# Attention on one core: negated maximum in one operation, values copied by ScalarE, expert search begun in a wait

## The chip, the cores and the metric

The kernel is one program on 1 core of a Trainium2 chip. The metric is the device time of one execution in microseconds. The kernel before ran three times: 809.0 us median, 808.64 to 810.63. The core's engines run their own instruction streams and meet only at semaphores: TensorE (PE in the profile, its weight loads PEld) multiplies and transposes into PSUM, VectorE (DVE) and ScalarE (ACT) work on PSUM and on the on-chip memory SBUF, GpSimd (POOL) works on SBUF and starts the scatters, SyncE (SP) starts most transfers.

## The reference, cut to what matters

Two layers on `x` of shape (8, 512, 128). The first is a state-space layer, and it is not touched. The second is a small transformer block: attention over the first axis (8 tokens per sequence, 512 sequences), and a mixture of 8 experts of which each token uses one.

```python
qkv = x @ Wqkv.T + bqkv                      # D = 128, 4 heads of 32
scores = einsum('bhqd,bhkd->bhqk', q, k) / sqrt(32)
att = softmax(scores, axis=-1)               # exp(s - max) / sum
o = einsum('bhqk,bhkd->bhqd', att, v);  mha = o @ Wo.T + bo
y = layer_norm(x + mha, g1, be1)
idx = argmax(y @ Wg.T, axis=-1)              # the first expert with the largest logit
z = layer_norm(y + expert[idx](y), g2, be2)  # expert e: relu(y @ W1[e] + b1[e]) @ W2[e] + b2[e]
```

For each token the kernel also needs the rank of the token among those of its expert, so that all tokens of one expert lie together when they are scattered to memory.

## The kernel before, in words

`build` runs `build_mamba` (the first layer), then `build_ffn`, which calls `build_attention` and `build_moe`. The change is in `build_attention` alone.

Attention works on NQ = 16 blocks of T = 256 tokens (G = 2 tiles of 128). A block holds 32 whole sequences, so its scores are computed as 128x128 products, and a mask matmul (line 1523) that adds a large negative number wherever query and key are of different sequences is part of each score. The loop `steps` (line 1171) runs 19 times on every engine. In step i four phases of four blocks lie side by side: `first` is block i's scores, maximum, exponentials and probability transposes; `second` is block i-1's attention output, output projection, residual add, statistics and normalisation; `third` is block i-2's expert logits; `fourth` is block i-3's ranks, places and scatter. The order of instructions on each engine is written out by hand in the functions `step`, and each engine keeps that order; there is no planner.

What the parts do, and where:

- TensorE (from line 1493): scores (1523, 1529), transposes of the next block's x (1498), attention output of the block before (1561), next q and k (1506), transposes of the normalised output `on` (1569), first half of the probability transposes (1575), output projection (1580), second half (1586), transposes of y (1591), next values (1514), ranks (1536 to 1540), logits (1610). The next values, the logits and the ranks share one PSUM tensor, `pV`, of one bank.
- VectorE (from line 1336): maximum of the scores `mx` (1399), negation `nmx` (1402), reciprocal of the softmax sums `rin` (1407), `on` (1410), copy `oT` (1414), `expert_of` of block i-2 (1346 to 1356, five operations on at most 16 values a partition: maximum of the logits `mxl`, comparison `eq`, candidates `cand`, their minimum `idx`, and the one-hot `oh`), residual add `ro` (1420), copy of half of the probabilities `prT` (1425), statistics (1429 to 1435), copy of the next values `v` (1389), copy of the logits `lg` (1444), `ranks_of` and `place_of` of block i-3 (1365 to 1384), normalisation `yn` (1455).
- ScalarE (from line 1281): copy `xT` (1286), eight exponentials with `nmx` as bias (1307), copies `qT`, `kT` (1291, 1292), `yT` (1315), the other half of `prT` (1319), a column of token numbers (1323).
- GpSimd (from line 1237): `rs` (1245), two operations that finish y (1247, 1252), the staged residual (1257), the next block's x plus a constant (1263), two indirect scatters (1273).

Every small operation of the search waits for the one before it by a semaphore. The copy of the values waits for their matmuls (`s_v`) and, from the second step on, stands behind the wait for the logits (`s_l`), since both read `pV`, which TensorE writes until then.

Of the kernel before, what the change touches and what calls it, by code (L numbers as in the profile page):

```python
# [5 lines left out]
ALU = mybir.AluOpType  # L6
ACT = mybir.ActivationFunctionType
AX = mybir.AxisListType
# [3 lines left out]
P = 128  # L12
# [886 lines left out]
def wait_if(eng, s, i, per, c):  # L899

    if isinstance(i, int) and i * per + c <= 0:
        return
    eng.wait_ge(s, i * per + c)
# [120 lines left out]
def build_attention(nc, shared, aw, x1_d, E, W1, b1, W2, b2, ysort_d, CAP, NT):  # L1024
# [9 lines left out]
    G = 2  # L1034
    U = 4
    NQ = NG // G
    S = 8
    TT = P // S
    HD = HEAD
    NH = DM // HD  # L1040
    SCALE = ATTENTION_SCALE
    T = G * P
# [16 lines left out]
    with ExitStack() as ctx:  # L1059
        def sb(name, shape, dt=F32):  # L1060
            return ctx.enter_context(nc.sbuf_tensor(name, shape, dt))

        def ps(name, shape, dt=F32):
            return ctx.enter_context(nc.psum_tensor(name, shape, dt))

        def sem(name):
            return ctx.enter_context(nc.semaphore(name))
# [4 lines left out]
        qT = sb("a_qT", [P, T])  # L1072
        kT = sb("a_kT", [P, T])
        v = sb("a_v", [P, 2, G, NH, C])
        mx = sb("a_mx", [P, NH, G])
        nmx = sb("a_nmx", [P, NH, G])
        pr = sb("a_pr", [P, NH, T])
        prT = sb("a_prT", [P, NH, T])
# [37 lines left out]
        pV = ps("a_pV", [P, 512])  # L1116
# [9 lines left out]
        s_v = sem("a_v_ready")  # L1126
        s_vc = sem("a_v_copied")
        s_sc = sem("a_scores_ready")
        s_mx = sem("a_max_ready")
        s_nm = sem("a_max_negated")  # L1130
        s_ex = sem("a_exp_ready")
        s_pt = sem("a_probs_transposed")
# [2 lines left out]
        s_o = sem("a_o_ready")  # L1135
# [16 lines left out]
        s_l = sem("a_logits_ready")  # L1152
# [16 lines left out]
        def is_last(i):  # L1169
            return isinstance(i, int) and i >= NQ - 1  # L1170

        def steps(eng, step):

            for i in range(NQ + 3):
                step(i, i % U, i // U, i < NQ, 1 <= i < NQ + 1, 2 <= i < NQ + 2, i >= 3)
# [5 lines left out]
        def scattered(q):  # L1181

            return 16 * G * q
# [97 lines left out]
        @block.scalar  # L1281
        def _(act):
            def x_copy(i):
                act.wait_ge(s_xt, i + 1)
                wait_if(act, s_v, i, 1, 0)
                nc.scalar.copy(xT[:], pA[:, 0]).then_inc(s_xtc, 1)

            def qk_copy(i):
                act.wait_ge(s_qk, i + 1)
                wait_if(act, s_sc, i, 1, 0)  # L1290
                nc.scalar.activation(qT[:], pA[:, 0], ACT.Identity, bias=bqs[:, 0:1], scale=SCALE).then_inc(s_qkc, 1)
                nc.scalar.activation(kT[:], pA[:, 1], ACT.Identity, bias=bq[:, 1:2]).then_inc(s_qkc, 1)

            x_copy(0)
            qk_copy(0)

            def step(i, k, q, first, second, third, fourth):
                ahead = first and not is_last(i)
                if ahead:
                    x_copy(i + 1)  # L1300
                if first:
                    act.wait_ge(s_nm, i + 1)
                    wait_if(act, s_pt, i, 1, 0)
                    for hd in range(NH):
                        for g in range(G):
                            c = slice(g * P, (g + 1) * P)
                            ex = nc.scalar.activation(pr[:, hd, c], pS[:, hd, 0, c], ACT.Exp, bias=nmx[:, hd, g:g + 1])  # L1307
                        if hd % 2:
                            ex.then_inc(s_ex, 1)
                if ahead:  # L1310
                    qk_copy(i + 1)
                if third:
                    act.wait_ge(s_yt, i - 1)
                    wait_if(act, s_l, i, 1, -2)
                    nc.scalar.copy(yT[:], pB[:, 0:T]).then_inc(s_ytc, 1)
                if first:
                    act.wait_ge(s_pt, i + 1)
                    wait_if(act, s_o, i, 1, 0)
                    nc.scalar.copy(prT[:, 0:2], pS[:, 0:2, 1]).then_inc(s_pta, 1)
                if third:  # L1320
                    if i >= 6:
                        act.wait_ge(s_sc4[(k + 2) % U], scattered(q - (k < 2)))
                    nc.scalar.copy(yst[:, (k + 2) % U, :, 2 * DM:2 * DM + 1],
                                   tok[:, bass.ds((i - 2) * G, G)].unsqueeze(2)).then_inc(s_ys, 1)

            steps(act, step)
            act.wait_ge(s_row, 1)
            zero_padding(act, mybir.EngineType.Activation, E // 2)
            act.wait_ge(s_eid, 1)
            es = shared["two_pairs"](eid_i, 0, mybir.EngineType.Activation, E - 1)  # L1330
            act.wait_ge(s_ew, 16 * shared["NEW"])
            for m in range(2):
                shared["load_w1"](act, m, es[2 * m:2 * m + 2])

        @block.vector
        def _(dve):
# [5 lines left out]
            def expert_of(i, k):  # L1342

                n = 4 * (i - 2)
                dve.wait_ge(s_lc, i - 1)
                nc.vector.tensor_reduce(mxl[:], lg[:, k], AX.X, ALU.max).then_inc(s_r3, 1)
                dve.wait_ge(s_r3, n + 1)
                nc.vector.tensor_tensor(eq[:], lg[:, k], mxl[:].unsqueeze(2).to_broadcast([P, G, E]),
                                        ALU.is_equal).then_inc(s_r3, 1)
                dve.wait_ge(s_r3, n + 2)  # L1350
                nc.vector.scalar_tensor_tensor(cand[:], eq[:], -float(E), iot8[:].unsqueeze(1).to_broadcast([P, G, E]),
                                               ALU.mult, ALU.add).then_inc(s_r3, 1)
                dve.wait_ge(s_r3, n + 3)
                nc.vector.tensor_reduce(idx[:, k], cand[:], AX.X, ALU.min).then_inc(s_r3, 1)
                dve.wait_ge(s_r3, n + 4)
                nc.vector.tensor_tensor(oh[:, k], iot0[:].unsqueeze(1).to_broadcast([P, G, E]),
                                        idx[:, k].unsqueeze(2).to_broadcast([P, G, E]), ALU.is_equal).then_inc(s_oh, 1)
# [25 lines left out]
                    dve.wait_ge(s_sc4[(k + 1) % U], scattered(q - (k < 3)))  # L1383
                nc.vector.tensor_copy(pidx[:, (k + 1) % U], pos[:]).then_inc(s_pos, 1)

            def v_copy(i, k):
                dve.wait_ge(s_v, i + 1)
                wait_if(dve, s_o, i, 1, -1)
                nc.vector.tensor_copy(v[:, k, :, :, 0:HD],
                                      pV[:, 0:T].rearrange("p (g h d) -> p g h d", g=G, h=NH)).then_inc(s_vc, 1)  # L1390

            v_copy(0, 0)

            def step(i, k, q, first, second, third, fourth):
                if first:

                    dve.wait_ge(s_sc, i + 1)
                    view = pS[:, :, 0].rearrange("p h (g k) -> p h g k", g=G)
                    nc.vector.tensor_reduce(mx[:], view, AX.X, ALU.max).then_inc(s_mx, 1)
                    dve.wait_ge(s_mx, i + 1)  # L1400
                    wait_if(dve, s_ex, i, 2, 0)
                    nc.vector.tensor_scalar(nmx[:], mx[:], -1.0, None, ALU.mult).then_inc(s_nm, 1)  # L1402
                if second:

                    dve.wait_ge(s_o, i)
                    o3 = pO[:, 0:G * NH * C].rearrange("p (g d) -> p g d", d=C)
                    nc.vector.reciprocal(rin[:], o3[:, :, HD]).then_inc(s_rin, 1)
                    dve.wait_ge(s_rin, i)
                    wait_if(dve, s_ot, i, 1, -1)
                    nc.vector.tensor_tensor(on[:].rearrange("p g (h d) -> p (g h) d", h=NH), o3[:, :, 0:HD],  # L1410
                                            rin[:].unsqueeze(2).to_broadcast([P, G * NH, HD]), ALU.mult).then_inc(s_on, 1)
                    dve.wait_ge(s_ot, i)
                    wait_if(dve, s_po, i, 1, -1)
                    nc.vector.tensor_copy(oT[:], pO[:, 0:T]).then_inc(s_otc, 1)
                if 3 <= i < NQ + 2:
                    expert_of(i - 1, (k + 1) % 2)
                if second:
                    dve.wait_ge(s_po, i)
                    dve.wait_ge(s_xb, i)
# [18 lines left out]
                    place_of(i, k, q)  # L1438
                if third:
                    dve.wait_ge(s_l, i - 1)  # L1440
                if first and not is_last(i):
                    v_copy(i + 1, 1 - k % 2)
                if third:
                    nc.vector.tensor_copy(lg[:, k % 2],
                                          pV[:, T:T + G * E].rearrange("p (g e) -> p g e", g=G)).then_inc(s_lc, 1)
                if i == NQ + 1:
                    expert_of(i, k % 2)
                if fourth and i != NQ + 1:
                    ranks_of(i)
                    place_of(i, k, q)  # L1450
                if second:
                    dve.wait_ge(s_rs, i)
                    wait_if(dve, s_ym, i, 1, -1)
                    for t in range(G):
                        nc.vector.tensor_scalar(yn[:, t], ro[:, t], mv[:, t, 0:1], rs[:, t:t + 1], ALU.subtract,
                                                ALU.mult).then_inc(s_yn, 1)

            steps(dve, step)

            step_c = [0]  # L1460
# [533 lines left out]
```

## Time and profile before

| | |
|---|---|
| runs, median (lowest to highest) | 809.0 us (808.64 to 810.63) |
| the profiled execution | 808.74 us, its span 807.0 us |
| TensorE matmul, busy | 616.9 us, 76% |
| VectorE, busy | 676.3 us, 84% |
| ScalarE, busy | 428.0 us, 53% |
| GpSimd, busy | 641.2 us, 79% |

The span is the time from the first to the last instruction in the trace; the execution's own time is a little longer. Busy shares are means over stages of different kinds. A row of the timeline gives start, duration, engine, line, operation, output and inputs by name, shapes and count, and in brackets the idle time of that engine before it with the instruction that ended it. A TensorE row joins several matmuls of one line; its duration includes the drain of the last one, so the next row may begin before it ends. In the same way a VectorE instruction that waits for nothing starts some 0.08 us before the one ahead of it has ended.

### The profile page before, as it was taken

To read this page: it belongs to the slowest core of one execution; us is meant where nothing else is said; L and a number is where in the kernel's file an instruction comes from. 1 tells how busy PE (TensorE), PEld (TensorE's weight loads), DVE (VectorE), ACT (ScalarE), POOL (GpSimd) and SP (SyncE) were. 2 spreads that over 40 slices of the span, in tenths; PEclk is the share of its full clock that TensorE was granted. 3 is DMA by queue.
4 is the path that set the end of the run, shared out by engine and by line. 5 is a ranking of instruction groups with operands and counts; after the bars stand their busy time and mean duration, and the time that the engine had idled before them with its cause. 6 is when DMAs were issued, how large, how long until landed. Compare 5 with 4: busy or idle time off the path is not lost. (4 is left out here: it accounts for less than half of the span.)

```text
span 807.0 us, 12226 instructions
## 1 busy us (share of the span) xinstructions
PE 616.9 (76%) x2800; PEld 369.1 (46%) x2800; DVE 676.3 (84%) x1375; ACT 428.0 (53%) x910; POOL 641.2 (79%) x437
## 2 busy tenths in 40 slices
PE   2587788798698797798797767769989984399980
PEld 1232333432433432432442423247777774388980
DVE  4598999999999999999999999936888887177774
ACT  1657358367367458457457444325545450267761
POOL 2859999899899899899899899813566677148887
PEclk9979899899899899899899889989999995699995
DMA  6324444354254244354344343041222321767730
GB/s 185 123 115 160 156 155 148 119 169 157 107 169 159 104 169 159 106 167 159 117 156 159 127 155 122 13 79 54 74 67 82 111 94 46 242 207 233 246 133 22
DMA packets 60069, 107.44 MB, mean 133 GB/s; under 512 B 12824, under 2 KB 34534, under 8 KB 60018
## 3 DMA queue, kind: packets, MB, share of 16 engines
q1 hardware_dynamic: 56018, 98.63, 37.2%
q0 software_dynamic: 2784, 6.37, 2.3%
q10 hardware_dynamic: 1216, 1.87, 0.7%
q8 instruction: 20, 0.33, 0.2%
q14 instruction: 31, 0.25, 0.1%
HBM read 82.83 MB, written 11.57 MB: 117 GB/s over the span
## 5 line engine op out<-in xcount | busy, mean ns | idle before, releaser
L378 POOL TENSOR_TENSOR hc<-hb,cR 128x1024 f32<-128x1024 f32 x127 | 297.4, 2358 | 24.0 <-DVE hb L700 23.0
L821 PE MATMUL pY<-hc,ident 128*128 128x512 f32 x508 | 251.1, 628 | 50.9 <-POOL hc L378 38.7
L501 ACT ACTIVATE pA<-delta,aneg 128x512 f32 (+1 forms) x256 | 173.9, 689 | 169.5 <-DVE hb L700 164.8
L821 PEld LDWEIGHTS pY<-hc,ident 128*128 128x128 f32 x508 | 95.3, 197 | 199.2 <-issue 117.3
L700 DVE TENSOR_TENSOR_SCAN hb<-pA,bt 128x512 f32<-128x512 f32 x144 | 167.7, 1199 | 0.3 <-ACT pA L501 0.3
L700 DVE TENSOR_TENSOR_SCAN hb<-pA,btp 128x512 f32<-128x512 f32 x112 | 134.5, 1207 | 10.5 <-ACT pA L501 9.3
L363 POOL TENSOR_TENSOR btp<-dtu,bR 128x1024 f32<-128x1024 f32 x56 | 132.2, 2361 | 4.6 <-DVE dtu L615 4.6
L688 DVE TENSOR_TENSOR bt<-pU,bR 128x1024 f32<-128x1024 f32 x72 | 86.1, 1195 | 1.2 <-ACT pU L462 1.2
L778 PE MATMUL pre<-xnT,wtap 128*128 (+1 forms) x128 | 61.2, 625 | 3.2 <-DVE delta L628 2.1
L1307 ACT ACTIVATE a_pr<-a_pS,a_nmx 128x128 f32<-128x128 f32 x128 | 34.8, 383 | 33.8 <-DVE a_nmx L1402 33.8
L1842 ACT ACTIVATE m_hT<-m_pH,m_w1s 128x128 f32<-128x128 f32 x156 | 42.7, 381 | 12.2 <-PE m_pH L1881 12.0
L624 DVE SCALAR_TENSOR_TENSOR pre<-sq,pre 128x1024 f32<-128x1024 f32 x32 | 39.2, 1224 | 11.7 <-ACT sq L481 11.1
L1750 POOL DMA_INDIRECT out<-m_fo,m_orow x39 | 39.2, 1005 | 10.5 <-issue 9.9
L809 PE MATMUL pre<-xall,ident 128*128 (+1 forms) x60 | 17.8, 394 | 37.1 <-DVE delta L628 36.4
L778 PEld LDWEIGHTS pre<-xnT,wtap 128*128 128x128 f32 x128 | 25.5, 201 | 35.9 <-issue 35.9
L1891 PE MATMUL m_pO<-w,m_hT 128*128 x312 | 38.9, 278 | 3.5 <-ACT m_hT L1842 1.8
L1881 PE MATMUL m_pH<-m_yT,m_w1s 128*128 128x128 f32 x312 | 40.6, 286 | 0.0
L1245 POOL TENSOR_TENSOR a_rs<-a_ve,a_mhalf 128x2 f32<-128x2 f32 x16 | 11.5, 720 | 35.6 <-DVE a_ve L1435 35.6
L1881 PEld LDWEIGHTS m_pH<-m_yT,m_w1s 128*128 128x128 f32 x312 | 39.1, 204 | 0.0
L1273 POOL DMA_INDIRECT ysort<-a_yst,a_pidx x32 | 32.4, 1011 | 8.4 <-issue 8.1
L1891 PEld LDWEIGHTS m_pO<-w,m_hT 128*128 128x128 f32 x312 | 36.5, 192 | 4.8 <-issue 4.8
L1740 POOL TENSOR_TENSOR m_rs<-m_ve,m_mhalf 128x4 f32<-128x4 f32 x21 | 22.5, 1073 | 20.0 <-DVE m_ve L1778 19.7
(218 smaller groups left out, 1067.9 us busy)
## 6 DMA issues: line engine op xcount, KB each, us to landing
bR<-bc_rows SPq DMA_DIRECT2D x64, 512.0 KB, 4.7
cR<-bc_rows SPq DMA_DIRECT2D x64, 512.0 KB, 3.9
m_w1s<-w1x SPq DMA_DIRECT2D x35, 322.0 KB, 3.3
m_rows<-ysort SPq DMA_DIRECT2D x39, 130.0 KB, 2.9
x_grouped<-a_xg SPq DMA_DIRECT2D x64, 32.0 KB, 1.9
w1x<-in_L_ffn_W SPq DMA_DIRECT2D x8, 256.0 KB, 3.3
w<-in_L_ffn_W SPq DMA_DIRECT2D x8, 256.0 KB, 3.9
a_xg<-x_grouped SPq DMA_DIRECT2D x14, 128.0 KB, 2.1
```

Of the source, the lines that this page charges most:

```text
L363: nc.gpsimd.tensor_tensor(btp[:, k % 2], dtu[:], bR[:, n // 2 % RQ, n % 2].unsqueeze(1).to_broadcast([P, H, L]), ALU.mult).then_inc(s_pb, 1)
L378: nc.gpsimd.tensor_tensor(hc[:, n % HCB], hb[:, n % 4], cR[:, n // 2 % RQ, n % 2].unsqueeze(1).to_broadcast([P, H, L]), ALU.mult).then_inc ...
L501: nc.scalar.activation(pA[:, h], at(delta, i, off=h * L), ACT.Exp, scale=aneg[:, h, n:n + 1]).then_inc(s_a, 1)
L624: nc.vector.scalar_tensor_tensor(pre[:], sq[:, k], quad[k][1], pre[:], ALU.add, ALU.mult).then_inc(s_qa, 1)
L688: nc.vector.tensor_tensor(bt[:, k % BTB], pU[:], bR[:, n // 2 % RQ, n % 2].unsqueeze(1).to_broadcast([P, H, L]), ALU.mult).then_inc(s_db, 1)
L700: nc.vector.tensor_tensor_scan(hb[:, n % 4, h], pA[:, h], b_of[:, h], 0.0, ALU.mult, ALU.add).then_inc(s_h, 1)
L778: mm = nc.tensor.matmul(pre[:, h], wtap[:, k, h * P:(h + 1) * P], tokens(i, k), start=(k == 0), stop=(k == KC - 1))
L821: mm = nc.tensor.matmul(pY[:, h], ident[:], hc[:, n % HCB, h], start=(n == 0), stop=(n == N - 1))
L1750: nc.gpsimd.indirect_dma_start(out=out_rows, out_offset=bass.IndirectOffsetOnAxis(ap=orow[:, q, k:k + 1], axis=0), in_=fo[:, q, k], in_off ...
L1842: nc.scalar.activation(hT[:, n % 2, k, b], pH[n % 2][:, k, b * P:(b + 1) * P], ACT.Relu, bias=w1s[:, n % LQ, k, DF + b:DF + b + 1]).then_i ...
L1881: mm = nc.tensor.matmul(pH[n % 2][:, k, b * P:(b + 1) * P], w1s[:, n % LQ, k, b * P:(b + 1) * P], yT[:, n % 2, k], start=True, stop=True)
L1891: mm = nc.tensor.matmul(pO[n % 2][:, k * DM:(k + 1) * DM], hT[:, n % 2, k, b], w2[:, bass.ds(e, 1), b * DM:(b + 1) * DM].rearrange("p o d ...
```

## The change

It has three parts. The maximum is computed with `negate=True` straight into `nmx`; `mx`, its semaphore and the separate multiplication go. The copy of the values moves from VectorE (`tensor_copy`) to ScalarE (`copy`), where it stands last in the step, behind a wait for the logits; VectorE now waits for that copy (`s_vc`) before it copies the logits. And `expert_of` is split: its first two operations (`mxl`, `eq`) run ahead of VectorE's wait for the transposes of `on`, the other three (`number_of`) stay behind `oT`.

```diff
-        mx = sb("a_mx", [P, NH, G])
-        s_mx = sem("a_max_ready")
@@ ScalarE
+            def v_copy(i, k):
+                act.wait_ge(s_v, i + 1)
+                wait_if(act, s_o, i, 1, -1)
+                nc.scalar.copy(v[:, k, :, :, 0:HD], pV[:, 0:T].rearrange("p (g h d) -> p g h d", g=G, h=NH)).then_inc(s_vc, 1)
+
             x_copy(0)
             qk_copy(0)
+            v_copy(0, 0)
...
                     nc.scalar.copy(yst[:, (k + 2) % U, :, 2 * DM:2 * DM + 1],
                                    tok[:, bass.ds((i - 2) * G, G)].unsqueeze(2)).then_inc(s_ys, 1)
+                if ahead:
+                    if third:
+                        act.wait_ge(s_l, i - 1)
+                    v_copy(i + 1, 1 - k % 2)
@@ VectorE
                 nc.vector.tensor_tensor(eq[:], lg[:, k], mxl[:].unsqueeze(2).to_broadcast([P, G, E]),
                                         ALU.is_equal).then_inc(s_r3, 1)
+
+            def number_of(i, k):
+
+                n = 4 * (i - 2)
                 dve.wait_ge(s_r3, n + 2)
...
-            def v_copy(i, k):
-                dve.wait_ge(s_v, i + 1)
-                wait_if(dve, s_o, i, 1, -1)
-                nc.vector.tensor_copy(v[:, k, :, :, 0:HD],
-                                      pV[:, 0:T].rearrange("p (g h d) -> p g h d", g=G, h=NH)).then_inc(s_vc, 1)
-
-            v_copy(0, 0)
...
-                    nc.vector.tensor_reduce(mx[:], view, AX.X, ALU.max).then_inc(s_mx, 1)
-                    dve.wait_ge(s_mx, i + 1)
                     wait_if(dve, s_ex, i, 2, 0)
-                    nc.vector.tensor_scalar(nmx[:], mx[:], -1.0, None, ALU.mult).then_inc(s_nm, 1)
+                    nc.vector.tensor_reduce(nmx[:], view, AX.X, ALU.max, negate=True).then_inc(s_nm, 1)
...
                                             rin[:].unsqueeze(2).to_broadcast([P, G * NH, HD]), ALU.mult).then_inc(s_on, 1)
+                if 3 <= i < NQ + 2:
+                    expert_of(i - 1, (k + 1) % 2)
+                if second:
                     dve.wait_ge(s_ot, i)
                     wait_if(dve, s_po, i, 1, -1)
                     nc.vector.tensor_copy(oT[:], pO[:, 0:T]).then_inc(s_otc, 1)
                 if 3 <= i < NQ + 2:
-                    expert_of(i - 1, (k + 1) % 2)
+                    number_of(i - 1, (k + 1) % 2)
...
                 if third:
                     dve.wait_ge(s_l, i - 1)
-                if first and not is_last(i):
-                    v_copy(i + 1, 1 - k % 2)
-                if third:
+                    if first and not is_last(i):
+                        dve.wait_ge(s_vc, i + 2)
                     nc.vector.tensor_copy(lg[:, k % 2],
                                           pV[:, T:T + G * E].rearrange("p (g e) -> p g e", g=G)).then_inc(s_lc, 1)
```

## Rows read from the trace of the kernel before

**Rows 1.** Windows, one step: length, then busy us (count) per engine, clock, DMA share, GB/s.
```profile
586.01:594.35 8.34, 7.62 (x73) 6.44 (x73) 7.08 (x28) 4.23 (x14) 5.62 (x7) 1.00 0.39 111
```

**Rows 2.** Waits from 569 to 653 us (ten steps): us in total, times, longest.
```profile
ACT a_pr L1307 <- DVE a_nmx L1402: 22.4, 10, 2.5
```

**Rows 3.** Timeline of the step from 586.01, in order of time.
```profile
586.01 1.22 DVE L1399 TENSOR_REDUCE a_mx<-a_pS 128x8 f32<-128x1024 f32 x1
586.69 1.11 PE L1506 MATMUL a_pA<-a_xT,a_wT 128*128 128x256 f32 x4
586.98 0.72 POOL L1252 TENSOR_TENSOR a_yst<-a_ym,a_be1b 128x256 f32<-128x256 f32 x1
587.26 0.47 DVE L1402 TENSOR_SCALAR a_nmx<-a_mx 128x8 f32<-128x8 f32 x1
587.65 0.19 DVE L1407 RECIPROCAL a_rin<-a_pO 128x8 f32<-128x8 f32 x1
587.66 0.72 POOL L1257 TENSOR_TENSOR a_yst<-a_xb,a_dbe 128x256 f32<-128x256 f32 x1
587.77 2.18 ACT L1307 ACTIVATE a_pr<-a_pS,a_nmx 128x128 f32<-128x128 f32 x8 [2.21 <-DVE a_nmx L1402]
587.87 0.42 DVE L1410 TENSOR_TENSOR a_on<-a_pO,a_rin 128x256 f32<-128x256 f32 x1
588.35 0.44 PE L1569 MATMUL a_pO<-ident,a_on 128*128 128x128 f32 x2 [0.55 <-DVE a_on L1410]
588.47 0.75 POOL L1263 TENSOR_TENSOR a_xb<-a_xg,a_cstb 128x256 f32<-128x256 f32 x1
588.83 0.42 DVE L1414 COPY a_oT<-a_pO 128x256 f32<-128x256 f32 x1 [0.53 <-PE a_pO L1569]
589.45 0.61 PE L1580 MATMUL a_pO<-a_wT,a_oT 128*128 128x128 f32 x4
589.78 0.52 ACT L1291 ACTIVATE a_qT<-a_pA,a_bqs 128x256 f32<-128x256 f32 x1
590.11 0.41 DVE L1420 TENSOR_TENSOR a_ro<-a_pO,a_xb 128x256 f32<-128x256 f32 x1
590.90 0.37 ACT L1315 COPY a_yT<-a_pB 128x256 f32<-128x256 f32 x1 [0.23 <-PE a_pB L1591]
591.33 0.61 PE L1610 MATMUL a_pV<-a_wgT,a_yT 128*128 128x8 f32 x4
591.65 0.21 ACT L1323 COPY a_yst<-token_rows 128x2 f32<-128x2 f32 x1
592.32 0.42 DVE L1389 COPY a_v<-a_pV 128x256 f32<-128x256 f32 x1
592.66 0.16 DVE L1444 COPY a_lg<-a_pV 128x16 f32<-128x16 f32 x1
593.52 0.37 ACT L1286 COPY a_xT<-a_pA 128x256 f32<-128x256 f32 x1 [1.66 <-PE a_pA L1498]
```

**Rows 4.** Timeline of TensorE in an early step.
```profile
547.18 1.11 PE L1506 MATMUL a_pA<-a_xT,a_wT 128*128 128x256 f32 x4
548.12 0.41 PE L1569 MATMUL a_pO<-ident,a_on 128*128 128x128 f32 x2
```

**Rows 5.** Timeline: the maximum of block 3 and of block 15.
```profile
560.99 1.22 DVE L1399 TENSOR_REDUCE a_mx<-a_pS 128x8 f32<-128x1024 f32 x1
...
661.32 1.21 DVE L1399 TENSOR_REDUCE a_mx<-a_pS 128x8 f32<-128x1024 f32 x1
```

**Rows 6.** Timeline: the negation in the first step.
```profile
540.04 0.17 DVE L1402 TENSOR_SCALAR a_nmx<-a_mx 128x8 f32<-128x8 f32 x1
```

**Rows 7.** Timeline of the tail: eq and the GpSimd additions around it.
```profile
671.98 0.73 POOL L1257 TENSOR_TENSOR a_yst<-a_xb,a_dbe 128x256 f32<-128x256 f32 x1
672.34 0.40 DVE L1348 TENSOR_TENSOR a_eq<-a_lg,a_mxl 128x16 f32<-128x16 f32 x1
672.79 0.77 POOL L1263 TENSOR_TENSOR a_xb<-a_xg,a_cstb 128x256 f32<-128x256 f32 x1
```

**Rows 8.** Page, part 2: TensorE's granted clock in tenths, 40 slices of the span.
```profile
PEclk9979899899899899899899889989999995699995
```

More of the change, by code:

```diff
@@ L1447, in step @@
                     expert_of(i, k % 2)
+                    number_of(i, k % 2)
                 if fourth and i != NQ + 1:
```

## The prediction

> **What bounds the kernel now.** The program is three stages in a row: the state-space layers up to about 530 us, attention from there to about 690 us, the experts behind it. The change lies in attention, so I read that stage alone: first its busy time and clock by window, then the waits, then one steady step in order of time. The window [rows 1] shows one step: 8.34 us, of which TensorE is busy 7.62 and VectorE 7.08, ScalarE only 4.23 and GpSimd 5.62, with TensorE's clock granted in full (the 2.4 GHz level). No engine is full, and two are near it, so the question is which wait closes the ring. The waits [rows 2] name it: over ten steps ScalarE's exponentials sit 22.4 us behind the negated maximum.
>
> The step in order of time [rows 3] shows the ring. I count from the start of the maximum, 586.01, which is the start of a step on VectorE: maximum at 0, negation at 1.25, reciprocal at 1.64, the exponentials at 1.76, transposes of the normalised output at 2.34, copy oT at 2.82, output projection at 3.44, residual add ro at 4.10, copy of the values at 6.31, copy of the logits at 6.65, and the next maximum at 8.34 (the end of the window). VectorE waits in it only once for long, 0.53 us ahead of oT; everything else runs one after the other. So the bound is VectorE's program order with two round trips through TensorE in it. TensorE is second: between its q/k matmuls (0.68) and the transposes at 2.34 lie 1.66 us, 0.55 of them idle. The same pair stood 0.94 us apart in an early step [rows 4]. TensorE's own round therefore closes in 8.34 - (1.66 - 0.94) = 7.62 us.
>
> The maxima start at 560.99 for block 3 and at 661.32 for block 15 [rows 5]: 12 steps in 100.33 us, 8.36 us each, which is the step above.
>
> **Part 1: negation inside the maximum.** One VectorE instruction and one semaphore step go, nothing is added. Between negation and reciprocal lie 0.39 us (587.26 to 587.65); the new maximum's 1.22 us end at 1.22, ScalarE follows a VectorE end by 0.04 (587.73 to 587.77), so the exponentials start at 1.26 in place of 1.76: 0.50 earlier. The reciprocal waits for nothing of the maximum, and consecutive VectorE instructions overlap by some 0.08, so it starts at about 1.14 in place of 1.64, also 0.50 earlier. Both branches that lead to the probability transposes (by the exponentials, and by the output projection that stands ahead of their second half on TensorE) move by the same 0.50, thus so do the copies prT and all behind them. Why so much for an operation on 8 values: it took 0.17 us in the first step [rows 6], but 0.47 in the steady ones, and there it ends at 587.73, 0.03 us after GpSimd's addition (586.98 + 0.72) [rows 3]. The tail has a row of the same kind, eq, 0.40 us long and ended 0.03 after the addition beside it [rows 7]. So these small operations sit out GpSimd's addition, and the removed one was such.
>
> No row shows a maximum with negation. Bounds: it costs nothing (the same 1,024 values are read once and 8 written), or as much as a second pass, another 1.22 us (the nearest row is the maximum itself). I take nothing, since the sign concerns 8 results or the same stream. A gain is excluded: the values read stay the same. The Trainium skill (Vector Engine (DVE) Microarchitecture Reference, section 2.3 The handlers used by existing operations) describes the sign flip as a constant set up for the instruction; by it the price is zero, and no run here has shown it yet.
>
> **Part 2: the copy of the values goes to ScalarE.** VectorE loses 0.34 us between start and start (592.32 to 592.66) and gains a wait ahead of the logits copy. ScalarE gains one copy; its own 128x256 copy from PSUM took 0.37 us (590.90) [rows 3]. It can begin when the logits are written (591.33 + 0.61 = 591.94) and ScalarE is free (591.65 + 0.21 = 591.86): at 591.97, ended 592.34, logits copy at 592.37. That is 0.29 earlier than 592.66, at TensorE's old timing. Bounds: 0.29 to 0.34 if the copy takes 0.37; about 0.14 if it takes 0.52 like the biased copies (589.78); and nothing, if ScalarE comes late to it. Queued behind it on ScalarE is the next x copy, which waits for its transposes until 593.52 anyway, so 1.15 us of cover hide the added copy; behind VectorE's wait stand the rank operations, the normalisation and the next maximum, all in the ring. Their 1.69 us (592.66 to the window's end at 594.35) stay.
>
> **Part 3: the search begins in the wait for the transposes.** Two of five small operations (maximum of logits, eq) move into the 0.53 us ahead of oT. Nothing is added. I value this at zero: with part 1 done, oT starts at 2.32 and the residual add cannot start before the output projection is written, 3.44 - 0.50 + 0.61 + 0.03 = 3.58; in the old order its five predecessors would have finished for 3.60. The bounds are -0.02 and, if the moved eq is held by GpSimd, a loss (below). Within the plan: eq would start at 1.9; GpSimd's addition runs from 1.65 to 2.37 (587.66), so eq ends near 2.40 and oT starts at 2.33 instead of 2.32. The third search operation then meets the addition of 588.47 to 589.22 and ends at 3.24; the last two, an estimated 0.2 us each (reciprocal to the operation behind it: 587.65 to 587.87), end at 3.65, and the residual add starts at 3.58 still.
>
> The Trainium skill (GPSIMD Engine Reference, section 8. Key points) says that GpSimd shares its SBUF interfaces with VectorE and that they contend for operations with two SBUF inputs or in a two-port mode. By it exactly the moved operations are at risk and the removed one was; the trace agrees with both halves (0.47 against 0.17 us; eq 0.40).
>
> **The sum.** VectorE's ring: 8.34 - 0.50 - 0.29 = 7.55. TensorE's ring: 7.62. The longer one counts: 7.62, or 0.72 us less a step, 8.6 us over 12 steps. The steps around: block 0 has no GpSimd work beside it and gains 0.17 + 0.04 = 0.2; block 1 waits for TensorE's attention output and gains nothing; block 2 gains the 0.50 less what TensorE's order lets through, 0.45; block 15 gains part 1's 0.50, and blocks 16 on nothing. Together 8.6 + 1.15 = 9.8 us. The profiled execution took 808.74 us (span 807.0), so 798.9; the median of the runs is 0.26 higher, and I forecast 799.2. All that stands behind attention hangs on VectorE's tile lists and moves along.
>
> **Rivals.**
> *ScalarE's copy gives nothing.* If the wait for it ends where the removed copy ended, only part 1 stays: 8.34 - 0.50 = 7.84, and 12 x 0.50 + 1.15 = 7.2 us, time 801.8. For it: ScalarE has four things to do between 590.9 and 591.9 and every one hangs on TensorE. Against: ScalarE was free 0.08 us before the logits came. Chance 0.20.
> *The moved eq is held over two additions.* GpSimd's additions stand 0.09 us apart (588.38 to 588.47). If eq did not get through between them, it would end at 3.24 and oT start at 3.16 in place of 2.32: 0.84 more on the whole ring, 7.62 + 0.84 = 8.46, 0.12 above today. 12 x 0.12 = 1.4, plus 0.34 in block 15 and some 0.8 in block 16, less 0.65 at the start: 1.9 us longer, 810.9. From a hold of 0.72 on the step is no faster. Against: the eq of the tail got through 0.05 us before the next addition began [rows 7]. Chance 0.05.
> *The negated maximum takes a second pass* (the other side). Place: the head of the ring. From 0.72 us more the steady step gains nothing; with 1.22 more it is 7.62 + 1.22 = 8.84, 0.50 above today: 6.0 us over 12 steps, 1.0 in block 0, 0.8 in block 2, 0.7 in block 15, in sum 8.5 longer, 817.5. For it speaks only that no row shows the operation. Chance 0.04.
> *The clock.* The granted clock by slices of 20.2 us [rows 8] is at 9 tenths or more in the loop, near half in the two slices from 666 us on (attention's tail and the hand-over to the experts), and near half again in the last. Where exactly it falls and rises may not move along with the work; matmuls that change to the other level may then cost or give back an estimated 1 to 2 us (an estimate: a step's TensorE work is 7.6 us at the full level, and some tenth or fifth of that may meet the other level). This widens the range, and with leftover cases (a step of 7.55 or of 7.7) it gets 0.09. The forecast keeps 0.62.
>
> **How the numbers follow.** The forecast's own range is 797.2 to 801.0 (steps of 7.55 to 7.70, the clock's 1 us). The range for 8 in 10 reaches over the first rival with its 1 to 2 us: 797.0 to 804.0. What a measurement of this kernel tells from no change is 0.3%, 2.4 us; faster means below 806.6. Forecast, first rival and the clock's case lie there: 0.91. Same is the held eq: 0.05. Slower is the second pass: 0.04.
>
> **What would show it.** The steady distance between two maxima should be 7.6 us; the maximum still 1.22; the exponentials 0.04 behind it; TensorE's wait ahead of the normalised output's transposes close to zero; a ScalarE copy a_v of 0.37 us that ends where VectorE's logits copy begins; eq lengthened to 0.4 to 0.5 and cand likewise, without a later residual add. Wrong would be: steps at 7.8 or above with VectorE waiting for a_v (first rival), oT more than 2.5 us behind the maximum (second), a maximum above 1.3 us (third), or a tail behind block 15 that gives back what the loop gained.

## The result, and the profile after

The changed kernel takes 802.61 us (median of 4 runs, 801.98 to 802.84), the kernel before 809.15 in the runs beside it; the ratio is 0.9909, 95% interval 0.9893 to 0.9925. The profiled execution took 801.98 us with a span of 800.2, 6.8 us less than before. Forecast were 799.2 and a range of 797.0 to 804.0: the direction and the range held, and the gain was about two thirds of the 9.8 us expected. The ratios here and below are given with their 95% intervals and are not the bare quotients of the medians.

The timeline of the changed kernel, a steady step from 583.60, answers to [rows 3]:

```profile
583.60 1.22 DVE L1404 TENSOR_REDUCE a_nmx<-a_pS 128x8 f32<-128x1024 f32 x1
584.45 1.11 PE L1511 MATMUL a_pA<-a_xT,a_wT 128*128 128x256 f32 x4
584.73 0.20 DVE L1409 RECIPROCAL a_rin<-a_pO 128x8 f32<-128x8 f32 x1
584.85 2.17 ACT L1311 ACTIVATE a_pr<-a_pS,a_nmx 128x128 f32<-128x128 f32 x8 [1.53 <-DVE a_nmx L1404]
585.25 0.73 POOL L1255 TENSOR_TENSOR a_yst<-a_xb,a_dbe 128x256 f32<-128x256 f32 x1
585.44 0.44 PE L1574 MATMUL a_pO<-ident,a_on 128*128 128x128 f32 x2
585.31 0.16 DVE L1354 TENSOR_REDUCE a_mxl<-a_lg 128x2 f32<-128x16 f32 x1
585.50 0.51 DVE L1356 TENSOR_TENSOR a_eq<-a_lg,a_mxl 128x16 f32<-128x16 f32 x1
585.93 0.41 DVE L1419 COPY a_oT<-a_pO 128x256 f32<-128x256 f32 x1
586.05 0.74 POOL L1261 TENSOR_TENSOR a_xb<-a_xg,a_cstb 128x256 f32<-128x256 f32 x1
586.26 0.57 DVE L1363 SCALAR_TENSOR_TENSOR a_cand<-a_eq,a_iota 128x16 f32<-128x16 f32 x1
587.18 0.42 DVE L1425 TENSOR_TENSOR a_ro<-a_pO,a_xb 128x256 f32<-128x256 f32 x1
589.06 0.37 ACT L1295 COPY a_v<-a_pV 128x256 f32<-128x256 f32 x1
589.30 0.17 DVE L1440 TENSOR_SCALAR a_ve<-a_mv 128x2 f32<-128x2 f32 x1
589.54 0.17 DVE L1448 COPY a_lg<-a_pV 128x16 f32<-128x16 f32 x1
591.26 1.22 DVE L1404 TENSOR_REDUCE a_nmx<-a_pS 128x8 f32<-128x1024 f32 x1
```

From maximum to maximum it is 7.66 us, 8.34 before. The exponentials stand 1.25 behind the maximum's start (1.76 before), the residual add at 3.58 (4.10), the logits copy at 5.94 (6.65). The idle time in brackets ahead of the transposes at 585.44 is gone. The comparison `eq` lasts 0.51 and ends at 586.01, 0.03 after GpSimd's addition (585.25 + 0.73), and `cand` ends 0.04 after the next; oT starts at 2.33 all the same. The other moved operation, `mxl`, took 0.16 inside the same addition (585.31) and was not held, though the prediction counted both as at risk.

The window of that step, and the wait of ScalarE over ten steps from 569 us, as before (columns as in [rows 1, 2]):

```profile
583.60:591.26 7.66, 7.50 (x74) 6.44 (x73) 6.92 (x26) 4.60 (x15) 5.62 (x7) 1.00 0.40 118
```
```profile
ACT a_pr L1311 <- DVE a_nmx L1404: 15.6, 10, 1.9
```

To see where the rest went I cut both spans at three instructions of VectorE: the maxima of blocks 0, 3 and 15, and the first operation on the padding rows, which opens the tile lists. All numbers are differences of starts from the timelines, in us; what lies behind the padding rows ends with the span, which is read to a tenth. The two ends of the tail, before (the first is in [rows 5]) and after:

```profile
685.22 0.17 DVE L1472 TENSOR_TENSOR a_pad<-expert_row,tokens_so_far 128x8 f32<-128x8 f32 x1
...
652.59 1.22 DVE L1404 TENSOR_REDUCE a_nmx<-a_pS 128x8 f32<-128x1024 f32 x1
...
677.92 0.17 DVE L1477 TENSOR_TENSOR a_pad<-expert_row,tokens_so_far 128x8 f32<-128x8 f32 x1
```

| | to block 0 | blocks 0 to 3 | 3 to 15 (12 steps) | tail: 15 to padding rows | rest | span |
|---|---|---|---|---|---|---|
| before | 538.78 | 22.21 | 100.33 | 23.90 | 121.78 | 807.0 |
| after | 538.56 | 21.50 | 92.53 | 25.33 | 122.28 | 800.2 |
| gain | 0.22 | 0.71 | 7.80 | -1.43 | -0.50 | 6.8 |

The loop gave 7.8 us. The tail, for which a gain of 0.5 was forecast, got 1.4 longer. One group of matmuls shows how: block 15's attention output. (The trace counts a matmul of this size twice: line 1561 issues 8, and the row has x16.) First before, then after, from the timelines, and under each windows around it:

```profile
663.65 0.44 PE L1569 MATMUL a_pO<-ident,a_on 128*128 128x128 f32 x2 [1.66 <-DVE a_on L1410]
...
668.39 1.97 PE L1561 MATMUL a_pO<-a_v,a_prT 128*128 128x33 f32 x16
...
670.40 0.21 DVE L1407 RECIPROCAL a_rin<-a_pO 128x8 f32<-128x8 f32 x1
...
664.60:667.60 3.00, 2.95 (x19) 2.80 (x17) 1.72 (x7) 0.76 (x4) 2.02 (x2) 0.50 0.15 54
668.20:670.90 2.70, 2.16 (x19) 2.05 (x18) 2.37 (x14) 0.23 (x2) 1.12 (x2) 1.00 0.00 0
668.00:672.00 4.00, 3.01 (x22) 2.50 (x22) 2.86 (x16) 0.43 (x2) 2.14 (x4) 0.90 0.00 0
```
```profile
654.44 0.69 PE L1574 MATMUL a_pO<-ident,a_on 128*128 128x128 f32 x2 [1.00 <-DVE a_on L1412]
...
659.63 3.60 PE L1566 MATMUL a_pO<-a_v,a_prT 128*128 128x33 f32 x16
...
663.27 0.21 DVE L1409 RECIPROCAL a_rin<-a_pO 128x8 f32<-128x8 f32 x1 [1.49 <-PE a_pO L1566]
...
659.00:663.00 4.00, 4.00 (x20) 4.00 (x20) 2.03 (x12) 0.28 (x2) 1.78 (x3) 0.50 0.06 20
654.20:664.00 9.80, 8.45 (x42) 7.86 (x42) 6.00 (x26) 2.78 (x11) 6.30 (x9) 0.50 0.08 28
```

The same 16 matmuls take 1.97 us with the clock granted in full, and 3.60 with 0.50 (the 1.2 GHz level), and the reciprocal stands behind them: 2.01 us from their start to its own before, 3.64 after, 1.63 more. The rest of the tail's 1.43 is small: from the maximum to these matmuls 7.07 before and 7.04 after, from the reciprocal to the padding rows 14.82 and 14.65. So the 0.50 that the negation should have given block 15 isn't there either. The level fell about 3 us behind the maximum before (after the transposes of 663.65, which took 0.44) and 1.3 us behind it after (the same transposes took 0.69, at half level). Before, it then stood at the full level once more, for some 3.4 us, over these very matmuls; after, it stayed at 0.50.

### The profile page after: what moved, and what is told of

Read it like the earlier page. It is cut to its first block and busy times, and to the rows that moved or that the text cites. A ratio compares the mean times of both kernels' runs of the same rounds, so it can differ in the third digit from the quotient of the medians.

```text
span 800.2 us, 12223 instructions
## 1 busy us (share of the span) xinstructions
PE 616.9 (77%) x2800; PEld 371.4 (46%) x2800; DVE 671.2 (84%) x1343; ACT 433.7 (54%) x926; POOL 640.8 (80%) x437
## 5 line engine op out<-in xcount | busy, mean ns | idle before, releaser
L1311 ACT ACTIVATE a_pr<-a_pS,a_nmx 128x128 f32<-128x128 f32 x128 | 34.8, 383 | 23.9 <-DVE a_nmx L1404 23.9
L778 PEld LDWEIGHTS pre<-xnT,wtap 128*128 128x128 f32 x128 | 25.5, 201 | 35.8 <-issue 35.8
L1745 POOL TENSOR_TENSOR m_rs<-m_ve,m_mhalf 128x4 f32<-128x4 f32 x21 | 22.5, 1074 | 20.0 <-DVE m_ve L1783 20.0
```

The lines of the kernel that those rows point to most:

```text
L778: mm = nc.tensor.matmul(pre[:, h], wtap[:, k, h * P:(h + 1) * P], tokens(i, k), start=(k == 0), stop=(k == KC - 1))
```

## The experiments

All ratios are against runs of the kernel before on the same chip; the table behind the last one has the stages of each kernel but the two with extra maxima, which stand in the text. Stages come from one profiled execution of each kernel.

**Only the negation.** The kernel before with this edit alone:

```diff
-    nc.vector.tensor_reduce(mx[:], view, AX.X, ALU.max).then_inc(s_mx, 1)
-    dve.wait_ge(s_mx, i + 1)
     wait_if(dve, s_ex, i, 2, 0)
-    nc.vector.tensor_scalar(nmx[:], mx[:], -1.0, None, ALU.mult).then_inc(s_nm, 1)
+    nc.vector.tensor_reduce(nmx[:], view, AX.X, ALU.max, negate=True).then_inc(s_nm, 1)
```

> The kernel before with the negation inside the maximum and nothing else. By the accounting of the prediction the head of the ring shortens by 0.50 us: steady distance between two maxima 7.84 us (8.34 before), 12 steps give 6.0 us, some 1.1 more in the first blocks. What the tail behind block 15 does is open: if it keeps the 23.9 us it had before (last maximum to the first operation on the padding rows), the time is 801.5 to 802.5 us; if it goes to the 25.3 us seen after, about 803.5. Rival (the negation is worth only its 0.17 us busy time plus a hand-over of 0.03): steps of 8.14, time about 806.

804.07 us, ratio 0.9931 (0.9912 to 0.9950). Steps of 7.84 as expected, 0.50 gained. The rival of 8.14 falls. The time is above both of the times expected. The six runs fall into two groups: three at 803.0 to 803.2 us with a mean clock of 0.916, three at 804.9 to 805.7 with 0.904. The profiled one is of the first group. So executions of one kernel differ by 2 us together with the clock, and where in the program the others lost it no trace shows.

**Without the moved search.** The changed kernel; `expert_of` and `number_of` both behind oT:

```diff
-                if 3 <= i < NQ + 2:
-                    expert_of(i - 1, (k + 1) % 2)
-                if second:
                     dve.wait_ge(s_ot, i)
...
                 if 3 <= i < NQ + 2:
+                    expert_of(i - 1, (k + 1) % 2)
                     number_of(i - 1, (k + 1) % 2)
```

> The changed kernel with all five search operations back behind the copy oT. Prediction's accounting: the move is worth nothing, steady step 7.62 to 7.67 us as in the changed kernel, time 802.6 give or take the tail. Rival A (the move is what lets oT and the residual add start in time): the residual add comes up to 0.2 us later, the steady step is 7.8 to 7.9, time about 805. Rival B (the moved comparison costs, because GpSimd's addition holds it until 0.02 to 0.1 us after oT's data are there): the step falls to 7.55 to 7.62, time 801.5 to 802.

802.15 us, ratio 0.9904 (0.9887 to 0.9922), not to be told from the changed kernel. Steps of 7.66. The move is worth nothing in the ring. This execution's tail is 23.43, with matmuls of 1.97: the 0.5 us under before that was forecast for block 15.

**Without ScalarE's copy.** The changed kernel; `v_copy` back on VectorE ahead of the logits copy, with `tensor_copy`, as in the kernel before:

```diff
-                    v_copy(i + 1, 1 - k % 2)        # ScalarE
...
+                if first and not is_last(i):        # VectorE
+                    v_copy(i + 1, 1 - k % 2)
```

> The changed kernel with the copy of the values back on VectorE. Prediction's accounting: 8.34 - 0.50 = 7.84 us a step (0.17 above the changed kernel's 7.67), 12 steps 2.0 us longer, time about 804.6 with the changed kernel's tail, 803.2 with the tail of before. Rival (the copy's new place is worth nothing, because TensorE's ring sets the step): step 7.67, time 802.6.

803.71 us, ratio 0.9933 (0.9914 to 0.9952). Steps of 7.84: the copy's place is worth 0.17 to 0.18.

**Without the negation.** The changed kernel with `mx` and the multiplication as before (the first diff reversed).

> The changed kernel with the maximum and the separate negation as before. Prediction's accounting: only ScalarE's copy counts, 8.34 - 0.29 = 8.05 us a step, 3.5 us over 12 steps, time about 805.5 with the tail of before and 807 with a tail of 25.3 us. Since the separate negation holds VectorE until GpSimd's addition has ended, its row should again read 0.47 us. The moved comparison then starts 0.5 later and may be held by the next addition instead (at most 0.3 us more: step up to 8.3). Rival (the parts overlap, the sum of single gains is far from the whole): step at 8.34 or at 7.9.

810.93 us, ratio 1.0010 (1.0000 to 1.0021). Expected were steps of 8.05 and 805.5 to 807 us: both missed. Steps are 8.16, 0.18 less than before, and 2.04 us less over the 12 steps, as the third run says; but the time does not show them. Its tail is 25.81 and its block 15 has the matmuls of 3.60 us; 1.2 more lie in the rest and 1.1 ahead of block 0, where nothing was changed.

**Filler in the tail of the changed kernel.** TensorE's waits of the last four steps get matmuls whose result nobody reads:

```diff
+            def fill(n):
+                for _ in range(n):
+                    nc.tensor.matmul(pA[:, 1], wT[:, 1], xT[:], start=True, stop=True)
...
+                if last:               # block 15, where queries_keys stands in other steps
+                    fill(3)
+                if i == NQ:
+                    fill(2)
...
+                if i == NQ:            # behind the transposes of on
+                    fill(1)
...
+                if i == NQ + 1:        # ahead of the transposes of y
+                    fill(10)
...
+                if last:               # where values stands in other steps
+                    fill(1)
+                if i == NQ:
+                    fill(1)
+                if i == NQ + 2:
+                    fill(6)
```

> The changed kernel, with 24 matmuls that nobody reads (128x256 into TensorE's idle q/k buffer) put into TensorE's waits in the last four steps, none ahead of a block 15 that still has its neighbours. Theory (the clock took the gain back): with TensorE kept busy the granted clock stays at or near the full level through attention's tail, the tail from the last maximum to the padding rows shrinks from 25.3 us to 22.5 to 23.5, loop unchanged at 7.67 a step, time 800 to 801. Rival (the tail is bound by VectorE and GpSimd, and its length has nothing to do with the clock): the tail stays at 25 us or grows by the filler's own time, 802.6 to 805.

800.15 us, ratio 0.9888 (0.9872 to 0.9904). The loop is the same (92.54), the tail 23.84 (22.5 to 23.5 was expected), the rest 121.39. Timeline and window of this kernel at block 15's attention output:

```profile
658.58 1.97 PE L1571 MATMUL a_pO<-a_v,a_prT 128*128 128x33 f32 x16
...
658.00:662.00 4.00, 3.93 (x33) 3.46 (x32) 3.26 (x19) 0.62 (x3) 2.58 (x4) 1.00 0.19 69
```

The clock is granted in full, the matmuls take 1.97 again. Further down, my own filler costs time: the last six (x12 in the row) ran largely at the lower level and held up the ranks.

```profile
671.16 4.52 PE L1552 MATMUL a_pA<-a_xT,a_wT 128*128 128x256 f32 x12
...
675.82 0.17 DVE L1377 TENSOR_TENSOR a_rank<-a_pV,tokens_so_far 128x16 f32<-128x16 f32 x1 [2.93 <-PE a_pV L1545]
```

VectorE waits 2.93 us there. Without these six it waits 0.45 (in the second candidate below), and with them at the full level 1.25 (in the first, where they take 2.84), so they cost some 2.5 us, 1.7 of it by the level.

**The same filler in the kernel before.**

> The kernel before with the same 24 matmuls in the last four steps. Theory: its tail was 23.9 us with part of it at the full clock, so it gains less than the changed kernel does, 0.5 to 1.5 us: 808 to 809. The distance to the changed kernel with the filler is then 7.8 us of the loop and 0.9 ahead of it, 8.2 to 9 in all, instead of 6.5. Rival (the tail of the changed kernel is longer for a reason of its own): the distance stays at 6.5.

808.37 us, ratio 0.9981 (0.9971 to 0.9990), tail 22.60. The spans of the two filled kernels are 7.9 us apart, their medians 8.2, where the unfilled ones are 6.8 and 6.5. This is weaker than it looks: of the 7.9, 0.7 lie ahead of block 0, where nothing differs, 0.7 in blocks 0 to 3 and 7.8 in the loop, and the changed kernel's tail is still 1.2 longer, because of the six late matmuls, which ran at the full level here.

**A negation that is not held.** The kernel before, the negation as a reduction over one element:

```diff
-    nc.vector.tensor_scalar(nmx[:], mx[:], -1.0, None, ALU.mult).then_inc(s_nm, 1)
+    nc.vector.tensor_reduce(nmx[:], mx[:].unsqueeze(3), AX.X, ALU.max, negate=True).then_inc(s_nm, 1)
```

> The kernel before with the separate negation written as a reduction over one element with negation, which reads and writes the same 8 values: same number of instructions, semaphores and waits. Theory (the tensor-scalar form sits out GpSimd's addition, the reduction form does not): its row falls from 0.47 to about 0.17 us, the exponentials start 0.30 earlier and the reciprocal 0.29 earlier, the steady step is 8.04 to 8.05, 12 steps give 3.5 us, time 805.5 to 806.5. Rival (the second dependent operation is slow in itself): row at 0.47, step at 8.34, time 809.3. If a reduction with negation took longer than a plain one, its row would show it above 0.17.

807.01 us, ratio 0.9968 (0.9956 to 0.9979), steps of 8.03. Its timeline:

```profile
594.07 0.72 POOL L1252 TENSOR_TENSOR a_yst<-a_ym,a_be1b 128x256 f32<-128x256 f32 x1
594.35 0.16 DVE L1402 TENSOR_REDUCE a_nmx<-a_mx 128x8 f32<-128x8 f32 x1
594.43 0.20 DVE L1407 RECIPROCAL a_rin<-a_pO 128x8 f32<-128x8 f32 x1
594.55 2.18 ACT L1307 ACTIVATE a_pr<-a_pS,a_nmx 128x128 f32<-128x128 f32 x8 [1.90 <-DVE a_nmx L1402]
```

It reads and writes the same 8 values, in the middle of the same addition, and takes 0.16 in place of 0.47. So 0.31 of the 0.50 was the hold, and 0.19 the operation and its hand-over. The time is 0.5 us above the range expected; the tail is 24.85, with matmuls of 3.60.

**Candidates.** The kernel without the moved search, with the filler; then without the last six matmuls of it.

> Candidate that should beat both: the changed kernel without the moved search (it was worth nothing) and with the filler in the tail. Steps 7.66, tail 22.5 to 23.5 us, time 799.5 to 801. Rival (the filler does nothing): 802.2.

799.64 us, ratio 0.9880 (0.9864 to 0.9897), tail 22.20 (22.5 to 23.5 was expected), with the last six matmuls at the full level:

```profile
671.14 2.84 PE L1550 MATMUL a_pA<-a_xT,a_wT 128*128 128x256 f32 x12
...
674.12 0.17 DVE L1377 TENSOR_TENSOR a_rank<-a_pV,tokens_so_far 128x16 f32<-128x16 f32 x1 [1.25 <-issue]
```

> As the candidate before it, without the last of its fillers (6 matmuls in the very last step, which at the half clock held the last ranks up by some 2.9 us in one profile of its kind). Expected: tail 21.0 to 22.2 us, time 798.0 to 799.5, the fastest so far. Rival (the last filler was what brought the clock to the experts' stage sooner): tail as said but the rest 0.5 us or more longer, 799.6 or above.

799.12 us, ratio 0.9858 (0.9840 to 0.9875), tail 21.48: the fastest, ahead of the changed kernel (0.9909). Between the two candidates the intervals overlap; the rest is 0.9 us longer in the second one, as its rival had it.

**Without the negation, with the short filler.**

> The changed kernel with the separate negation as before, with the same short filler. Without the filler its loop was 2.0 us shorter than before and its time was not shorter at all (810.93 against 809.61), with a tail of 25.8 us. Theory (the tail took the 2 us through the clock): with the filler the tail is 21.5 to 22.5 us and the time 805.5 to 806.8, 1.5 to 2.5 us under the kernel before with the filler (808.4). Rival (moving the copy costs elsewhere what it gives in the loop): 808 or above.

806.96 us, ratio 0.9961 (0.9949 to 0.9973), tail 21.83, matmuls of 1.97; the time is 0.2 above the range expected. Against the filled kernel before (0.9981) that is 0.2% less, and the intervals just touch. The two differ in the filler too: this one lacks the last six matmuls, and its tail is 0.8 shorter, as the second candidate's is 0.7 shorter than the first's. So the loop's 2 us are in the spans (806.4 and 804.4), but this pair does not show that the time has them back.

**The changed kernel, later by one and by three maxima.** In block 3, ahead of the real one:

```diff
+                    if i == 3:
+                        for _ in range(1):          # 3 in the second kernel
+                            nc.vector.tensor_reduce(mx[:, _], view, AX.X, ALU.max)
```

> The changed kernel with one extra maximum in block 3, whose result nobody reads (1.22 us on VectorE): everything behind it runs about 1.2 us later, with the same instructions in the tail. Theory (when the clock falls and rises in the tail is a matter of where the tail lies in time, so the tail's length varies by 1 to 2 us with a mere shift): loop 93.7 us, tail anywhere from 23.3 to 25.8, different from 25.3 in at least one of the two shifted kernels. Rival (the longer tail belongs to the instructions of the changed kernel): tail 25.2 to 25.5 in both, time 803.8.

> The same with three extra maxima in block 3, 3.6 us in all: loop 96.2 us. Theory: as for the run before, the tail again at another length within 23.3 to 25.8 us. Rival: tail 25.2 to 25.5, time 806.3.

803.18 us (0.9903, 0.9885 to 0.9920; single runs 800.60 to 803.60) and 806.72 us (0.9953, 0.9936 to 0.9969). Tails of 24.76 and 25.34, both with the matmuls of 3.60. The first tail lies outside the rival's 25.2 to 25.5 and the second inside, and this pair does not decide. Nor was it a mere shift by 1.2 and 3.6 us: counted from block 0's maximum, block 15's came 0.5 and 4.5 us later than in the changed kernel. In the second kernel TensorE sat idle for 2.83 us beside the extra maxima, and its clock fell to 0.50 in the loop itself (567.8 to 571.1).

The stages of the profiled executions, each from its own timelines (columns as above; the last is block 15's attention output):

| | blocks 0 to 3 | 3 to 15 | steady step | tail | rest | matmuls |
|---|---|---|---|---|---|---|
| before | 22.21 | 100.33 | 8.34 | 23.90 | 121.78 | 1.97 |
| after | 21.50 | 92.53 | 7.66 | 25.33 | 122.28 | 3.60 |
| negation only | 21.62 | 94.29 | 7.84 | 23.45 | 122.91 | 1.97 |
| without search move | 21.47 | 92.43 | 7.66 | 23.43 | 122.20 | 1.97 |
| without ScalarE's copy | 21.50 | 94.28 | 7.84 | 24.87 | 122.40 | 3.60 |
| without negation | 22.19 | 98.29 | 8.16 | 25.81 | 122.96 | 3.60 |
| after, filler | 21.49 | 92.54 | 7.66 | 23.84 | 121.39 | 1.97 |
| before, filler | 22.19 | 100.30 | 8.34 | 22.60 | 121.38 | 1.97 |
| negation not held | 21.89 | 96.68 | 8.03 | 24.85 | 121.20 | 3.60 |
| first candidate | 21.49 | 92.55 | 7.66 | 22.20 | 121.77 | 1.97 |
| second candidate | 21.48 | 92.45 | 7.66 | 21.48 | 122.71 | 1.97 |
| without negation, short filler | 22.19 | 98.27 | 8.16 | 21.83 | 122.40 | 1.97 |

Of the unfilled kernels of this table, those with 1.97 have tails of 23.4 to 23.9, those with 3.60 tails of 24.8 to 25.8. All of them have the same matmuls for that block. In every unfilled profile the level falls to 0.50 within 4 us of block 15's maximum. In the three with 1.97 it stands at the full level once more for some 3.4 us, over these matmuls; in the four with 3.60 it does not.

## Why the prediction was right in its mechanism and too high in its size

The measured 802.61 lies inside the wide range (797.0 to 804.0) and outside the forecast's own (797.2 to 801.0). The wide one reached so far for the sake of the first rival, whose mechanism did not happen. So the ring was understood, and that the range held owes something to luck. What came is what the prediction priced as the clock's case.

**Part 1 was right to the hundredth.** 0.50 a step was forecast; 8.34 - 7.84 came. The bound of a second pass falls, and with it the rival of 817.5: the maximum's median is 1.220 us with negation and 1.216 without. The hold by GpSimd is shown by the unheld form.

**Part 2 was mis-sized: 0.29 forecast, 0.17 to 0.18 measured** (7.84 to 7.66; 8.34 to 8.16). ScalarE's copy came and ended where the rows put it, 5.46 and 5.83 behind the maximum. But the logits copy started at 5.94 and not at 5.86. The plan had left out `ve` on VectorE ahead of it, which ended at 5.87 by itself; the copy began 0.07 behind that end and 0.11 behind ScalarE's, where the removed copy, which waited for nothing any more, began 0.06 ahead of `ve`'s end (592.32, with `ve` from 592.21 for 0.17). Which of the two set the 0.07 is not separated. The program behind it took 1.72 in place of 1.69. So the ring of VectorE is 8.34 - 0.50 - 0.18 = 7.66. TensorE's is just under it: its q/k matmuls and the transposes of `on` stand 0.99 apart (584.45 to 585.44) against 0.94 in the early step, so 7.66 - 0.05 = 7.61. The first rival (nothing from the copy, 7.84 and 801.8 us) has the time nearly right and the mechanism wrong: the steps were not 7.84.

**Part 3 was right: zero in the ring**, by the kernel without it. Both holds came as forecast, with `eq` until 2.41 and oT at 2.33; the second rival (held over two additions) did not happen.

**The loop in sum:** 8.6 forecast, 7.8 measured. 0.04 a step (7.66 in place of 7.62) is 0.5; the other 0.3 is one step of 8.04 and one of 7.84 early in the loop, against one of 8.62 before. Every unfilled kernel of the table with the negation inside the maximum has a step of 8.03 or 8.04 among the loop's first two; in the changed kernel VectorE idles 0.39 us ahead of that step's logits copy (574.21) with nothing in the profile that releases it, and what causes it stays open. Blocks 0 to 3 gave 0.71, 0.65 was forecast.

**The step that failed is the last of the sum**: "block 15 gains part 1's 0.50, and blocks 16 on nothing", and all behind moves along. The tail got 1.43 longer, 1.9 off the forecast, and the rest 0.5. I had named the clock as a case of 1 to 2 us and given it 0.09 beside the leftovers. Shown is that the clock carries the tail's loss in the profiled executions: the 16 matmuls in front of the waiting reciprocal cost 1.63 us more at the half level, and with TensorE kept busy they take 1.97 again. That the distance between the medians went from 6.5 to 8.2 us agrees with it and does not prove it (above). What makes the level differ is not settled, not even whether it goes with the kernel: each kernel was profiled once, and the runs of "negation only" differ by 2 us among themselves together with their clock. It isn't the moved search as such (the kernel "without ScalarE's copy" has it and 3.60, but so has "negation not held", without it), nor did the two kernels with extra maxima, 0.5 and 4.5 us later, undo it. That the 0.5 us of the rest has the same cause is argued, not shown: it lies between 121.2 and 123.0 over all kernels.

## What to carry to other kernels

A ring can be priced from the timeline by start-to-start distances to a few hundredths a step (here 0.50 forecast and 0.50 measured), provided that nothing on the engine is left out and that an operation behind a new wait is given its full hand-over, without the overlap of the one it replaces (here 0.08 us a step). Then cut the span into stages before believing the sum: a gain in a dense loop can be half undone in a thin tail, where TensorE idles and its clock falls, and a few matmuls that nobody reads, put only where it waits anyway, may be worth as much as a reordering (here 2.5 us, 802.15 to 799.64), or hold up real work where they meet the lower level. And one profile tells the level of one execution, not of the kernel. Small operations on VectorE beside GpSimd's elementwise work are priced by the form they have, not by their size (0.47 and 0.16 us for the same 8 values).

## What was not expected of the hardware

A tensor-scalar operation on 8 values took 0.47 us beside a GpSimd addition and a reduction on the same values 0.16. The comparison with two inputs in SBUF had a median of 0.50 us in the changed kernel and up to 0.72 where it began with the addition. GpSimd's own `rs` operation (0.72 us, 128x2) did not hold the two-input operation `mine` beside it, which took 0.17 (590.05, with `rs` at 589.55):

```profile
589.55 0.72 POOL L1243 TENSOR_TENSOR a_rs<-a_ve,a_mhalf 128x2 f32<-128x2 f32 x1 [0.27 <-DVE a_ve L1440]
...
590.05 0.17 DVE L1386 TENSOR_TENSOR a_mine<-a_rank,a_oh 128x16 f32<-128x16 f32 x1
```

And the six unfilled kernels whose loops were 2 to 8 us shorter than before's had their tails anywhere from 0.5 us shorter to 1.9 us longer: one median alone would have called the kernel without the negation a change worth nothing.
